# A one-core AdaLN block (linear attention and a routed FFN) whose hardware loops mark their closing branch at the top of each turn

## The chip, the cores and the metric

The kernel runs on one core of a Trainium2 chip. A core has five engines with an instruction stream each: PE (TensorE, matmuls), DVE (VectorE), ACT (ScalarE), POOL (GpSimd) and SP (SyncE, which only issues DMAs here). Each stream is read by a sequencer, which executes branches, register arithmetic and semaphore waits itself and hands the rest to its engine. [...] The metric is the time on the device in microseconds (us), lower is better; three runs of the kernel before gave 885.35, 885.83 and 888.04, median 885.83.

## The reference

Eight sequences of 512 tokens with 256 channels pass one transformer block. A small matrix product of `silu(c)` gives six modulation rows per sequence. Cut to what matters:

```python
mod = (silu(c) @ wmod).reshape(8, 6, 1, 256)
sa, ca, ga, sb, cb, gb = (mod[:, i] for i in range(6))   # ga, gb kept away from zero
h = layernorm(x) * (1 + ca) + sa
q, k, v = split(h @ w_qkv)                # 16 heads of 16; RoPE on q and k; elu(.) + 1
# causal linear attention: running sums of k v^T and of k, quotient at each token
x = x + ga * (attention(q, k, v) @ w_out)
h = layernorm(x) * (1 + cb) + sb
probs = softmax(h @ router_w.T); topv, topi = top_k(probs, 2)
# each token: two of 8 experts, gelu(h @ w1[e]) @ w2[e], weighted by normalised topv
x = x + gb * moe(h)
```

## The kernel before, in words

The kernel is written engine by engine: each engine has one Python function that writes out its own stream, and no scheduler reorders anything. It has three stages.

**Attention stage (to about 415 us).** The 4096 tokens are 32 chunks of 128, four chunks for each of the 8 sequences. A list for each engine (`ORDER_PE`, `ORDER_DVE` and so on) names the steps of a chunk in the order in which the engine issues them, each with a lag in chunks, so that an engine works on several chunks in a turn. `steps_a` writes the stream: the first two sequences (eight chunks) unrolled, then a hardware loop `Fori(2, B - 1)` over five sequences with four chunks to a turn, then the last sequence and the lags unrolled. Beside the attention this stage splits the FFN's weights into two half-precision parts (`L567` on DVE is the low part), and it computes the router's logits.

**Routing stage (to about 460 us).** The top two experts, the place of each token in its expert's list, and the tables of indices are computed once, without a loop.

**FFN stage (from about 460 us).** The chosen (token, expert) pairs fill 71 blocks of 128 rows. For each block POOL gathers rows (`L864`, `L866`), PE computes the hidden layer (`L1310`, `L1312`) and the output (`L1326`, `L1328`), ACT and DVE do the gelu and the splitting, and POOL adds the result to the output by a scattered DMA (`L881`). `steps_c` writes the stream: eight blocks unrolled, then a hardware loop `Fori(1, MAXB // UC)` of seven turns with eight blocks each, then the rest unrolled. SP has no part in this stage and no such loop.

A hardware loop closes with a register addition and a compare-and-branch back to its top, on each engine's sequencer apart: four taken branches and a fifth that falls through in the attention stage, six and a seventh in the FFN stage. The loop's counter lives in a register, and the first thing of a turn is a register operation that copies it (an `ISA` row of line `L328` or `L338` in the order, `FUSED_REGOPS` in the trace). Nothing synchronises the engines at a loop's end.

The order of the work at the top of a turn, on which the prediction speaks: in the attention loop DVE begins with the statistics of the next rows of `x` (`L439`, then `L445`), and its last work before the branch is the quotient `attn` (`L540`). PE begins with the transposes of `attn` (`L1168`). In the FFN loop PE reads the experts of its eight blocks from memory (`L1293`, a load into a register and its decoding), then transposes (`L1160`); DVE begins with the sum of the two output parts (`L692`), for which it waits for ACT's copy (`ra`, `L894`).

Of the kernel before, what the change touches and what calls it, by code (L numbers as in the profile page):

```python
# [35 lines left out]
B, S, D = 8, 512, 256  # L36
# [12 lines left out]
MAXB = (2 * T + E * (P - 1)) // P  # L49
UC = 8  # L50
# [59 lines left out]
def adaln_block(nc, x, w_qkv, w_out, router_w, w1, w2, c_in, wmod, rope_cos, rope_sin, out):  # L110
    ctx = ExitStack()
    with ctx:
# [208 lines left out]
        def steps_a(eng, step, order, after=None, when=0):  # L321


            for c in range(2 * CPB):
                step(At(0, c, CPB))
                if c == when and after:
                    after()
            with eng.Fori(2, B - 1) as b:  # L328
                for c in range(CPB):
                    step(At(b, c, CPB))  # L330
            for c in range(CPB + max(lag for _, lag in order)):
                step(At(B - 1, c, CPB))

        def steps_c(eng, step):

            for c in range(UC):
                step(At(0, c, UC))
            with eng.Fori(1, MAXB // UC) as b:  # L338
                for c in range(UC):
                    step(At(b, c, UC))  # L340
            for c in range(MAXB % UC + LAG_C):
                step(At(MAXB // UC, c, UC))
# [51 lines left out]
        def _(dve):  # L394
# [167 lines left out]
            def weights_low(m):  # L562
# [6 lines left out]
                last.then_inc(a_["wlo"], 1)  # L569

            steps_a(dve, steps_of(ORDER_DVE, {
                "st": first_stats, "mv": lambda m: mean_var(m, 0, "st", "mv"),
                "ve": steadied, "nb": offset, "hlo": h_rest, "vlo": v_low,
# [114 lines left out]
            def step_c(a):  # L688
# [23 lines left out]
                if a.inside(MAXB):  # L712
# [5 lines left out]
                    for g, ready, done in ((0, "gA", "glA"), (1, "gB", "glB")):  # L718
# [4 lines left out]
                            .then_inc(c_[done], 1)  # L723

            steps_c(dve, step_c)


        @block.gpsimd
        def _(pool):
# [75 lines left out]
            def rotated(m):  # L805
                wait(pool, a_["rope"], m.n + 1)
                g.tensor_tensor(ra[:, :], ra[:, :], rb[:, :], ALU.add).then_inc(a_["R"], 1)

            steps_a(pool, steps_of(ORDER_POOL, {
                "rs": root,  # L810
                "xm": lambda m: modulated(m, h[:, :], mod_a, 1, ALU.mult, "xn", s_moda, "xm"),
# [60 lines left out]
            def step_c(a):  # L872
# [4 lines left out]
                if m.inside(MAXB):  # L877
# [5 lines left out]
                                         compute_op=ALU.add).then_inc(s_sc, 16)  # L883

            steps_c(pool, step_c)
            pool.wait_ge(s_sc, 16 * MAXB)


        @block.scalar
        def _(act):  # L890
# [120 lines left out]
            def weights_high(m):  # L1011
                wait(act, s_w[m.p], 16 * (m.pairs + 1))
                copy(piece(m, 0, 0), staged(m, 0), WS)
                copy(piece(m, 0, 1), staged(m, 1), WS).then_inc(a_["whi"], 1)

            steps_a(act, steps_of(ORDER_ACT, {
                "xn": first_normalised, "hhi": h_high, "vhi": v_high, "exp": relu_exp, "shi": stack_high,
                "qTs": q_copy, "kTs": k_copy, "sh0": lambda m: scores_high(m, 0), "sh1": lambda m: scores_high(m, 1),
# [17 lines left out]
            def step_c(a):  # L1036
# [7 lines left out]
                if a.inside(MAXB):  # L1044
# [4 lines left out]
                    for g, ready, done in ((0, "sA", "gA"), (1, "sB", "gB")):  # L1049
# [5 lines left out]
                            .then_inc(c_[done], 1)  # L1055

            steps_c(act, step_c)


# [408 lines left out]
```

## Time and profile before

| | value |
|---|---|
| median of three runs | 885.83 us (885.35 to 888.04) |
| the profiled execution, whole | 888.29 us |
| its span, first to last instruction | 886.5 us |
| granted TensorE clock, mean over the span | 0.936 of full |
| busy: PE, DVE, ACT, POOL | 718.6, 693.5, 603.6, 569.9 us |
| one turn of the attention loop | 45.3 to 46.0 us |
| one turn of the FFN loop | 44.8 to 45.0 us, one of 48.8 us |

The page lists busy time by engine, then the span in 40 slices. Register, branch and semaphore instructions are not busy time; they run on the sequencers, which the trace marks by a q behind the engine's name (DVEq, PEldq). [...]

### The profile page before, as it was taken

To read this page: it belongs to the slowest core of one execution; us is meant where nothing else is said; L and a number is where in the kernel's file an instruction comes from. 1 tells how busy PE (TensorE), PEld (TensorE's weight loads), DVE (VectorE), ACT (ScalarE), POOL (GpSimd) and SP (SyncE) were. 2 spreads that over 40 slices of the span, in tenths; PEclk is the share of its full clock that TensorE was granted. 3 is DMA by queue.
4 is the path that set the end of the run, shared out by engine and by line. 5 is a ranking of instruction groups with operands and counts; after the bars stand their busy time and mean duration, and the time that the engine had idled before them with its cause. 6 is when DMAs were issued, how large, how long until landed. Compare 5 with 4: busy or idle time off the path is not lost.

```text
span 886.5 us, 27028 instructions
## 1 busy us (share of the span) xinstructions
PE 718.6 (81%) x8131; PEld 526.6 (59%) x8132; DVE 693.5 (78%) x1597; ACT 603.6 (68%) x1169; POOL 569.9 (64%) x563
## 2 busy tenths in 40 slices
PE   4477777777777777774447999999999999999994
PEld 1245555555555555553125777777776777777773
DVE  3589999999999999974974777787876777777773
ACT  2488888888888888862005767676765676767763
POOL 5457777777777777753633667666765666666632
PEclk7799999999999999975557999999999999999998
DMA  5123343434233333311011433333333333333320
GB/s 193 52 61 106 97 132 96 130 95 130 95 122 94 107 107 115 101 45 49 6 44 53 71 63 71 68 67 71 71 69 54 71 69 71 70 71 69 69 40 1
DMA packets 53814, 70.23 MB, mean 79 GB/s; under 512 B 8984, under 2 KB 44200, under 8 KB 53760
## 3 DMA queue, kind: packets, MB, share of 16 engines
q0 software_dynamic: 18176, 27.06, 16.5%
q1 hardware_dynamic: 35568, 42.45, 15.2%
q8 instruction: 32, 0.52, 0.2%
q14 instruction: 22, 0.18, 0.1%
q10 hardware_dynamic: 16, 0.02, 0.0%
HBM read 48.34 MB, written 22.07 MB: 79 GB/s over the span
## 4 chain that ended last, share of the span: by engine, by line
PE 50%; DVE 28%; issue 9%; POOL 5%; ACT 3%; another core or an unknown queue 2%; DMA 1%; DVEq 1%; SPq 0%; POOLq 0%; ACTq 0%
PE hidden L1310 14%; PE bank L1326 13%; PE bank L1328 7%; PE hidden L1312 7%; DVE amlo L513 5%; DVE w L567 4%; DVE w1lo_k L567 4%; PE hidden L1115 2%; PE bank L1160 2%; DVE xt L633 1%; DVE feat L507 1%; PE bank L1066 1%; DVE x L554 1%; DVE hT L473 1%
## 5 line engine op out<-in xcount | busy, mean ns | idle before, releaser
L1310 PE MATMUL hidden<-qstT,w1hi_k 128*128 128x256 f16 x1136 | 203.9, 276 | 6.4 <-DVE am L716 5.6
L1312 PE MATMUL hidden<-qstT,w1lo_k 128*128 128x128 f16 x1136 | 198.6, 221 | 1.1 <-issue 1.1
L1326 PE MATMUL bank<-w,amhi 128*128 x568 | 188.9, 380 | 4.8 <-issue 4.1
L1328 PE MATMUL bank<-w,amlo 128*128 x568 | 154.9, 273 | 0.0
L881 POOL DMA_INDIRECT out_dram<-x,si x71 | 120.3, 1694 | 44.6 <-issue 21.5
L722 DVE TENSOR_TENSOR amlo<-am,amhi 128x512 f16<-128x512 f32 x142 | 98.3, 692 | 60.6 <-ACT am L1054 52.4
L1310 PEld LDWEIGHTS hidden<-qstT,w1hi_k 128*128 x1136 | 112.2, 99 | 20.9 <-issue 6.6
L1312 PEld LDWEIGHTS hidden<-qstT,w1lo_k 128*128 x1136 | 112.1, 99 | 3.6 <-issue 2.0
L1053 ACT ACTIVATE amhi<-am 128x512 f16<-128x512 f32 x142 | 88.2, 621 | 14.2 <-DVE am L716 13.2
L1326 PEld LDWEIGHTS bank<-w,amhi 128*128 128x128 f16 x568 | 55.6, 98 | 67.0 <-issue 7.4
L1054 ACT ACTIVATE am<-am 128x512 f32<-128x512 f32 x142 | 87.4, 615 | 0.0
L1115 PE MATMUL hidden<-later,ident_b 128*128 128x512 bf16 x128 | 39.6, 392 | 55.4 <-ACT qstT L894 28.7
L866 POOL DMA_INDIRECT wqlo<-shares,gi x71 | 67.9, 956 | 21.6 <-issue 17.1
L513 DVE SCALAR_TENSOR_TENSOR amlo<-hidden,amhi 128x1024 f16<-128x1024 f32 x64 | 78.0, 1218 | 3.5 <-ACT amhi L986 2.6
L789 POOL TENSOR_TENSOR h<-h,am 128x256 f32<-128x256 f32 x64 | 47.1, 736 | 51.5 <-ACT h L918 45.3
L894 ACT ACTIVATE feat<-hidden 128x512 f32<-128x512 f32 x71 | 42.3, 595 | 53.1 <-PE hidden L1312 42.2
L864 POOL DMA_INDIRECT xt<-ffn_rows,gi x36 | 39.9, 1108 | 54.3 <-DVE x L702 34.9
L986 ACT ACTIVATE amhi<-hidden 128x1024 f16<-128x1024 f32 x64 | 65.6, 1024 | 11.5 <-PE hidden L1123 10.5
L864 POOL DMA_INDIRECT stage<-ffn_rows,gi x35 | 37.9, 1082 | 54.7 <-DVE x L702 40.0
L894 ACT ACTIVATE rb<-hidden 128x512 f32<-128x512 f32 x71 | 42.5, 598 | 37.7 <-PE hidden L1312 32.5
L789 POOL TENSOR_TENSOR h<-h,mod_b 128x256 f32<-128x256 f32 x64 | 59.7, 932 | 9.0 <-ACT h L918 8.8
L779 POOL TENSOR_TENSOR rstd<-var,minus_half 128x2 f32<-128x2 f32 x37 | 28.3, 765 | 57.1 <-DVE var L452 57.0
(223 smaller groups left out, 2028.0 us busy)
## 6 DMA issues: line engine op xcount, KB each, us to landing
stage<-in_L_ffn_w_dram SPq DMA_DIRECT2D x32, 512.0 KB, 3.8
xt<-in_L_attn_x_dram SPq DMA_DIRECT2D x32, 128.0 KB, 2.1
out_dram<-x SPq DMA_DIRECT2D x32, 128.0 KB, 1.7
ffn_rows<-h SPq DMA_DIRECT2D x32, 128.0 KB, 1.7
ffn_rows<-am SPq DMA_DIRECT2D x32, 128.0 KB, 1.7
am<-mod_rows SPq DMA_DIRECT2D x16, 128.0 KB, 3.5
mod_b<-mod_rows SPq DMA_DIRECT2D x8, 256.0 KB, 3.9
am<-mod_rows SPq DMA_DIRECT2D x7, 256.0 KB, 3.7
```

The lines of the kernel that those rows point to most:

```text
L513: v.scalar_tensor_tensor(out=amlo[:, g, :, :], in0=hidden[1][:, :, :], scalar=0.0, in1=amhi[:, g, :, :], op0=ALU.max, op1=ALU.subtract)\
L722: v.tensor_tensor(glo[:, a.p, h_], g32[:, a.p, h_], ghi[:, a.p, h_], ALU.subtract)\
L789: g.tensor_tensor(dst, dst, rows[:, bass.ds((m.b % 2) * 2 * D + part * D, D)], op).then_inc(a_[done], 1)
L864: g.indirect_dma_start(xg[q], None, rows_d, bass.IndirectOffsetOnAxis(ap=gi[:, q, 0:1], axis=0)).then_inc(s_g[q], 16)
L881: g.indirect_dma_start(out_rows, bass.IndirectOffsetOnAxis(ap=si[:, m.c % GB:m.c % GB + 1], axis=0), yw[:, m.p, :], None, bounds_check=T - ...
L894: return v.activation(out_, in_, ACT.Copy, scale=scale)
L1053: v.activation(ghi[:, a.p, h_], g32[:, a.p, h_], ACT.Gelu, scale=1.0 / WS)
L1054: v.activation(g32[:, a.p, h_], g32[:, a.p, h_], ACT.Gelu, scale=1.0 / WS)\
L1310: t.matmul(dst.rearrange("p (q n) -> p q n", q=2), w1s[0][k][g][:, w_], both, start=(k == 0), stop=False)
L1312: last = t.matmul(dst[:, P:2 * P], w1s[1][k][g][:, w_], both[:, 0, :], start=False, stop=(k == KT - 1))
L1326: t.matmul(y[:, :], ghi[:, m.p, c_m], w2s[mt // 2][:, bass.ds(w_, 2 * D)], start=(mt == 0), stop=False)
L1328: last = t.matmul(y[:, D:2 * D], glo[:, m.p, c_m], w2s[mt // 2][:, bass.ds(w_, D)], start=False, stop=(mt == MT - 1))
```

## The change

The two loops are opened by another call, which does two things. It names the one engine that the loop runs on, as the method on the engine did before, and it sets `hint_back_edge`. [...] The compare-and-branch and all else stay as they were.

```diff
@@ steps_a @@
-            with eng.Fori(2, B - 1) as b:
+            with nc.Fori(2, B - 1, engines=[eng.engine], hint_back_edge=True) as b:
                 for c in range(CPB):
                     step(At(b, c, CPB))
@@ steps_c @@
-            with eng.Fori(1, MAXB // UC) as b:
+            with nc.Fori(1, MAXB // UC, engines=[eng.engine], hint_back_edge=True) as b:
                 for c in range(UC):
                     step(At(b, c, UC))
```

On DVE, at the top of the attention loop (`L328`; the row above is the quotient of the unrolled part, `L439` computes the address of the statistics' input):

```order
 L540 TENSOR_TENSOR attn<-bank,den 128x256
 L328 UNCONDITIONAL_BRANCH
+L328 BRANCH_PREFETCH_HINT
 L328 ISA
 L439 ISA
```

One instruction has been put between the loop's entry and the copy of the counter; nothing else moved.

On PE, at the top of the FFN loop (`L338`; the row above is the last matmul of the unrolled part, `L1293` the load of the experts):

```order
 L1328 MATMUL bank<-w_3,amlo 128x256
 L338 UNCONDITIONAL_BRANCH
+L338 BRANCH_PREFETCH_HINT
 L338 ISA
 L1293 TENSOR_LOAD wqlo
```

Here too one instruction came in, and the order of the rest is the same. ACT and POOL have the same addition at both loops, SP at the first, so nine places in the code, and executed five times a loop and engine in the attention stage and seven times in the FFN stage.

## Rows read from the trace of the kernel before

**Rows 1.** The page's first part, the busy time of each engine.

```profile
PE 718.6 (81%) x8131; PEld 526.6 (59%) x8132; DVE 693.5 (78%) x1597; ACT 603.6 (68%) x1169; POOL 569.9 (64%) x563
```

**Rows 2.** Busy time by stretch, one row a turn; the header names the columns.

```profile
core 0: us, PE busy (x) PEld busy (x) DVE busy (x) ACT busy (x) POOL busy (x), PEclk, DMA share, GB/s
99.40:145.40 46.00, 34.89 (x546) 25.60 (x544) 42.42 (x88) 39.06 (x75) 34.62 (x36) 1.00 0.36 110
...
558.00:602.90 44.90, 44.28 (x418) 34.26 (x416) 34.68 (x80) 31.62 (x65) 30.11 (x25) 1.00 0.38 71
```

**Rows 3.** DMA queues, 99 to 145 us: queue, kind: packets, MB, share.

```profile
q8 instruction: 4, 0.07, 0.5%
q14 instruction: 4, 0.03, 0.3%
```

**Rows 4.** DMA queues, 145 to 328 us, the whole list.

```profile
q1 hardware_dynamic: 16896, 19.93, 34.7%
```

**Rows 5.** Of the DMA queues, 513 to 558 us.

```profile
q8 instruction: 4, 0.07, 0.6%
```

**Rows 6.** DMA queues, 558 to 831 us, the whole list.

```profile
q0 software_dynamic: 12395, 18.77, 37.6%
```

**Rows 7.** Sequencer rows of L328: ns min/median/max, first and last start.

```profile
L328 DVEq FUSED_REGOPS  x5: 62/63/74, 98.4 to 281.6; - x5
...
L328 DVEq COMPARE_BRANCH  x5: 50/56/67, 144.0 to 327.1; - x5
...
L328 PEldq COMPARE_BRANCH  x5: 76/208/234, 145.4 to 328.0; - x5
```

**Rows 8.** The chain of waits, 142 to 150 us: start, length, what.

```profile
143.98 0.06 DVEq L328
...
144.41 0.05 issue
144.46 0.14 DVEq L439
```

**Rows 9.** DVE's timeline, same place; in brackets the idle time before.

```profile
144.05 0.41 DVE L540 TENSOR_TENSOR attn<-bank,den 128x256 f32<-128x256 f32 x1
144.64 0.43 DVE L439 BATCH_NORM_STATS2 st<-xt 128x6 f32 x1 [0.18 <-issue]
```

**Rows 10.** DVE's timeline where the loop falls through, 326.5 to 329 us.

```profile
327.12 0.41 DVE L540 TENSOR_TENSOR attn<-bank,den 128x256 f32<-128x256 f32 x1
327.45 0.42 DVE L439 BATCH_NORM_STATS2 st<-xt 128x6 f32<-128x256 f32 x1
```

**Rows 11.** The timeline of the other engines, 144.5 to 149 us.

```profile
144.05 1.02 ACT L894 ACTIVATE qstT<-hidden 128x1024 f16<-128x1024 f16 x1
...
146.10 0.70 POOL L779 TENSOR_TENSOR rstd<-var,minus_half 128x2 f32<-128x2 f32 x1 [1.34 <-DVE var L452]
...
147.30 0.38 PE L1168 MATMUL bank<-ident,attn 128*128 128x128 f32 x2
```

**Rows 12.** SP's waits: us in total, times, longest.

```profile
SPq L383 <- POOL h L789: 234.2, 32, 9.7
```

**Rows 13.** PE's branch in the FFN loop, columns as rows 7.

```profile
L338 PEldq COMPARE_BRANCH  x7: 79/218/239, 558.0 to 831.2; - x7
```

**Rows 14.** PE's semaphore checks, 558 to 561 us, as rows 7.

```profile
L107 PEldq EVENT_SEMAPHORE  x2: 51/51/51, 559.2 to 559.5; - x2
```

**Rows 15.** PE's timeline, 557.9 to 561 us.

```profile
558.07 0.27 PE L1328 MATMUL bank<-w,amlo 128*128 x1
...
560.13 0.39 PE L1160 MATMUL bank<-ident,kstT 128*128 128x128 f16 x4
```

**Rows 16.** DVE's timeline at the top of the FFN loop's third turn.

```profile
607.15 0.42 DVE L692 TENSOR_TENSOR ra<-bank,ra 128x256 f32<-128x256 f32 x1 [1.04 <-ACT ra L894]
```

**Rows 17.** The page: instruction queue, and time from issue to landing.

```profile
q8 instruction: 32, 0.52, 0.2%
...
xt<-in_L_attn_x_dram SPq DMA_DIRECT2D x32, 128.0 KB, 2.1
```

## The prediction, made before the changed kernel was run

> **What bounds the kernel now.** I read the page's busy times first, then the windows cut at the loops' turns, then the instruction queues, and last the rows around a turn's end. The busy times [rows 1] show PE at 81% and DVE at 78% of the span, which says little, since they bound different stages. The windows say it [rows 2]: in a turn of the attention loop (46.0 us) DVE is busy for 42.4 us and PE for 34.9; in a turn of the FFN loop (44.9 us) PE is busy for 44.3 us and DVE for 34.7. So what the change does to DVE's stream counts in the attention loop, and what it does to PE's in the FFN loop.
>
> The change aims at code that has to be fetched after a branch. Whether that happens can be read: code comes over queues of the kind "instruction", in packets of 0.52 MB / 32 = 16 KB on the larger one [rows 17]. During the first turn of the attention loop, four such packets land on q8 and four on q14 [rows 3]. During the four later turns, 145 to 328 us, with all the taken branches in it that PE, DVE, ACT and POOL make in this loop after their first, the whole list of queues is one data queue; no code is fetched at all [rows 4]. The FFN loop is the same: four packets on q8 in its first turn [rows 5], and none in the 273 us of the six turns that follow [rows 6]. PE's body is by far the longest: 546 matmuls and 544 weight loads in a turn [rows 2] beside its register work, and even that stays in the core. So no back-edge, neither the first (its target is not fetched again in 145 to 328 us) nor a later one, waits for code.
>
> The branches' own times agree. PE's compare-and-branch takes 208 to 234 ns where it is taken and 76 where it falls through [rows 7]; in the FFN loop it is 218 and 79 [rows 13]. DVE's takes 50 to 67 [rows 7]. None is a microsecond long, as a transfer from memory would make it: the nearest row for that, from issue to landing of a load of x, is 2.1 us [rows 17].
>
> [...] Rows 3 to 6 show a body of over a thousand PE instructions turning without a fetch. [...]
>
> **What the change costs, part by part.** What comes in is one sequencer instruction at the top of every turn. Nothing is removed, and no DMA, wait or matmul is moved.
>
> *DVE, attention loop.* Here a turn's top lies on the chain of waits: the branch for 0.06 us, the end of `attn`, 0.05 of issue, then 0.14 of the address arithmetic of L439, and the statistics [rows 8]. The sequencer is the later one, since `attn` starts at 144.05 and takes 0.41, and the statistics begin at 144.64 after 0.18 us of idle time put down to issue [rows 9]. Thus an instruction more is not hidden on this engine. Its price is not in the trace of before. The nearest row is the counter's copy on the same sequencer, 62 to 74 ns of duration [rows 7]; the bounds are 0 (it vanishes in another step's shadow) and, for one that takes as long as the address arithmetic with the gap ahead of it, 0.14 + 0.05 = 0.19 us [rows 8]. I take 0.10, the copy plus a gap of some 0.04. The loop has five tops (one entered, four branched to): 5 x 0.10 = +0.5 us, between 0 and +0.95.
>
> *The same branch, if the hint makes it cheaper.* Between the start of `attn` and that of the statistics lie 144.64 - 144.05 = 0.59 us where the branch is taken [rows 9], and 327.45 - 327.12 = 0.33 where it falls through [rows 10]. A taken branch and what comes with it (the copy of the counter among it) thus costs DVE 0.26 us. That is all that there is to win: 4 x 0.26 = 1.0 us, if a hinted branch cost nothing. I take 0, since the target's code is there without it.
>
> *The other engines in the attention loop: nothing.* ACT's branch lies beside a copy of 1.02 us [rows 11]. POOL then waits 1.34 us for DVE anyway. PE's branch is at 145.4 [rows 7], and the first matmul of the new turn, the transpose of `attn`, at 147.30 [rows 11]: 1.9 us of issued matmuls cover it. SP waits 234.2 us in all for POOL's rows [rows 12]. If this cover were gone, each would pay the same 0.1 us a turn, and the wait in which it ends is another engine's.
>
> *PE, FFN loop: nothing.* The branch is at 558.0 [rows 13] while matmuls go on, as the one at 558.07; the new turn's first transpose starts at 560.13 [rows 15]. Its sequencer makes its checks for it at 559.2 to 559.5 [rows 14], so it is 560.1 - 559.3, about 0.8 us, ahead of the engine, after the copy, the load of the experts and their decoding. A hint of 0.1 us leaves 0.7. DVE's first step there waits 1.04 us for ACT's copy [rows 16] in the turn shown. If the hint were not hidden in this loop, seven tops at 0.10 would add 0.7 us, at 0.19 1.3 us.
>
> Sum: +0.5 us, bounds -1.0 and 0.95 + 1.3 = +2.3. The profiled execution took 888.29 us, 1.8 more than its span of 886.5 and 2.5 more than the median of the runs, 885.83. The sum is made on the span, where the turns are; it is set on the median: 885.83 + 0.5 = **886.3 us**, with its own range from 884.8 to 888.1.
>
> **Rivals.**
>
> *The hinted branch gets cheap.* PE's branch shows 208 ns against 76, so there is something about a taken branch that isn't a fetch. For: this difference and DVE's 0.26 us. Against: PE's is covered [rows 15], so only DVE's part counts. It gives -1.0 + 0.5 = -0.5, 885.3 us. [...]
>
> *The hint is wrong once a loop.* It announces a taken branch in the last turn too, where the loop falls through. If the sequencer then lacks the code behind the loop, that engine waits for it, up to the 2.1 us of a load [rows 17]: on DVE at 327 us the whole, on PE at 831 us 2.1 - 0.7 = 1.4. It gives 0.5 + 2.1 + 1.4 = +4.0, 889.8 us. Against: the code behind a loop had come in before its first turn was over, as no packet falls between 145 and 328 us [rows 4].
>
> *The hint fetches what is there.* It could start a transfer of the target in each turn without looking, into the place of code that the body still needs. The sequencer would then wait at the branch or at a later line. That decides once the wait is longer than the engine's lead, 0.7 us on PE and nothing on DVE. With 2.1 us a wait: DVE 4 x 2.1 = 8.4, PE in the FFN loop 6 x 1.4 = 8.4, sum with the hint itself 17.3, 903.1 us; slower. For: something has to be done at a hint, and a body that brought in four packets of 16 KB [rows 3] may leave little spare room. Against: the loops run at present without a single fetch, and a fetch ahead has a turn of 45 us to land in.
>
> *The hint does nothing at all*, not even cost: 885.8 us, told from the forecast by no measurement of the time.
>
> **How the numbers follow.** The forecast with the case of no effect: 0.75 (886.3). Cheap branches 0.10 (885.3). Wrong once a loop 0.07 (889.8). Fetching what is there 0.06 (903.1). The last 0.02 is for a gain that no row shows. A measurement of this kernel can tell about 0.3% from no change, 2.7 us here: below 883.2 is faster, above 888.5 slower. Faster takes the 0.02, and 0.03 for the chance that shifted starts change the one long turn or the stretch between the loops. Slower takes the 0.06, most of the 0.07, and 0.02 for the same shifts: 0.14. The rest, 0.81, is the same. The range reaches from 884.2, below the cheap branches, to 889.6, close to the case of the fall-through.
>
> **What would show each step.** A new sequencer row at L328 and L338, five and seven times, gives the price of the hint. The instruction queues between the first turn's end and the loop's end stay empty, and q8 at 32 packets; more packets would speak for the last rival. DVE's idle time ahead of L439 rises from 0.18 us to about 0.28. PE's compare-and-branch stays at 208 to 239 ns; if it falls to 80 the first rival holds. The attention turns grow by 0.1 us of 45.8 and the FFN turns not. I am wrong if code is fetched in a later turn, if idle time appears right behind a loop's last turn, or if any turn changes by half a microsecond.

## The result: slower by 1.8%, and the profile after

| | before | after |
|---|---|---|
| median of four runs each | 886.93 us (885.35 to 891.35) | 903.83 us (899.94 to 906.54) |
| profiled execution, whole | 888.29 us | 901.86 us |
| its span | 886.5 us | 900.0 us |
| granted clock, mean | 0.936 | 0.923 |

The ratio is 1.018, with an interval of 1.012 to 1.024. The forecast was 886.3 us in 884.2 to 889.6. The time measured lies far outside, on the slow side.

The page's busy times say little again: the counts of instructions are those of [rows 1], DVE is 1.4 us below, and PE 12 us above. PE's surplus is no new work, as its count is the same; by the windows below 4.0 us of it stand between the loops, at a mean clock of 0.80 for 0.81, and 3.2 behind the FFN loop, at 0.90 for 0.93. The hints are in none of these counts. They stand as rows of the sequencers (`PEldq`, `DVEq` and so on), and the whole trace has 27081 instructions for 27028: 53 more, five engines times five turns and four times seven.

```profile
PE 730.5 (81%) x8131; PEld 532.7 (59%) x8132; DVE 692.1 (77%) x1597; ACT 604.5 (67%) x1169; POOL 569.9 (63%) x563
```

**Where the time went.** I cut both traces at PE's compare-and-branches. First, before: the stretch from the last branch of the attention loop to the first of the FFN loop, and the stretch from the FFN loop's end to the program's. Columns as rows 2.

```profile
328.00:558.00 230.00, 171.02 (x1794) 123.18 (x1793) 171.99 (x472) 124.65 (x244) 134.59 (x136) 0.81 0.26 63
831.20:886.50 55.30, 43.48 (x391) 32.27 (x388) 33.90 (x74) 30.06 (x61) 22.32 (x16) 0.93 0.19 30
```

The same two stretches after, and between them one turn of the FFN loop:

```profile
328.90:563.90 235.00, 175.01 (x1797) 125.20 (x1796) 170.58 (x473) 125.11 (x244) 134.69 (x136) 0.80 0.25 62
...
563.90:609.40 45.50, 44.91 (x417) 34.38 (x416) 34.69 (x80) 31.63 (x65) 29.84 (x25) 1.00 0.36 67
...
837.60:900.00 62.40, 46.66 (x388) 33.74 (x386) 32.65 (x71) 29.51 (x60) 21.05 (x16) 0.90 0.18 27
```

The span's 13.5 us are then: +0.9 up to the end of the attention loop, +5.0 behind it, +0.5 in the second to seventh turn of the FFN loop, +7.1 behind that. Of the 5.0 us, 4.4 lie ahead of the FFN loop's entry (185.1 us from the branch to it before, 189.5 after) and the rest in its first turn. So 11.5 of 13.5 us lie where a loop has just fallen through. The FFN turns hide something in their sum: five of the six grew from about 44.9 to 45.5 us, and the one long turn was 46.2 instead of 48.8. That long turn is there in every profiled execution, between 45.9 and 48.9 us, with the hint and without it. What sets it is open. So this pair of profiles shows too little of the turns' cost: the six turns took 273.7 to 275.8 us in the four profiled kernels with the change's hint on PE in this loop (the change twice, `ffn_only`, `pe_only` below), and 270.7 to 273.2 in the three that leave PE's loop as it was (before, `attn_only`, `rest_only`), on average about 2 us less.

**Code that comes one turn too late.** DMA queues after, 99 to 145 us, the attention loop's first turn (columns as rows 3):

```profile
q8 instruction: 3, 0.05, 0.4%
q14 instruction: 1, 0.01, 0.1%
```

Before it was four and four [rows 3]. That a queue of the kind "instruction" carries code is my reading of its name; for it speaks that such a packet falls into waits for issue shown below, of 3.94 and 3.07 us on PE and 3.1 on DVE. The packet of q8 that is gone is the turn's last. Before, from 140 to 145 us, one is there; after, from 140 to 145.7, none is:

```profile
q8 instruction: 1, 0.02, 1.2%
```

From 145 to 328 us nothing is fetched, as before [rows 4]. The same in the first turn of the FFN loop, from 1 to 2 us before its entry to its end: before (511 to 558 us)

```profile
q8 instruction: 5, 0.08, 0.7%
q14 instruction: 3, 0.02, 0.2%
```

and after (517 to 564 us), with nothing on q14:

```profile
q8 instruction: 4, 0.07, 0.6%
```

The page has 32 packets and 0.52 MB on q8 before and after [rows 17]. So I read it as the same code, whose last piece, which lies behind the loop, no longer comes ahead: before, it lands in 552 to 554 us, ahead of the branch at 558.0; after, in 840 to 842 us, behind the last branch. PE's timeline behind the FFN loop shows it; the branch was at 837.6 us:

```profile
839.50 0.27 PE L1310 MATMUL hidden<-qstT,w1hi_k 128*128 128x256 f16 x1
839.61 0.22 PE L1312 MATMUL hidden<-qstT,w1lo_k 128*128 128x128 f16 x1
843.77 0.37 PE L1310 MATMUL hidden<-qstT,w1hi_k 128*128 128x256 f16 x1 [3.94 <-issue]
843.94 0.31 PE L1312 MATMUL hidden<-qstT,w1lo_k 128*128 128x128 f16 x1
844.04 0.42 PE L1310 MATMUL hidden<-qstT,w1hi_k 128*128 128x256 f16 x1
844.26 0.31 PE L1312 MATMUL hidden<-qstT,w1lo_k 128*128 128x128 f16 x1
844.36 0.42 PE L1310 MATMUL hidden<-qstT,w1hi_k 128*128 128x256 f16 x1
```

PE stops in the middle of a block's matmuls, 3.94 us long, and waits for nothing that the profile shows ("issue"). In 840 to 843 us the queue list has the one packet on q8 (`q8 instruction: 1`), as the cause should have, and `pe_only` has one in its wait of 3.07 us too. Before, no wait of PE put down to issue in this stretch is longer than 0.5 us. The wait costs more than its length: behind these 3.9 us, in which PE was busy for 0.03, the granted clock is 0.50.

```profile
839.80:843.70 3.90, 0.03 (x1) 0.00 (x0) 2.31 (x7) 0.59 (x3) 2.79 (x3) 0.98 0.39 53
843.70:847.00 3.30, 3.23 (x21) 2.66 (x22) 0.16 (x1) 0.60 (x1) 2.25 (x2) 0.50 0.42 89
```

A pair of `L1310` and `L1312` then takes 0.32 us (844.04 to 844.36) where 0.22 to 0.23 us do in the blocks at a granted clock of 1.00; ten pairs in 3.3 us make another 1.0 us. Before, PE waited 0.49 us for issue ahead of the `L1326` that closes this block, and after it no longer does, so the block ends 4.5 us later and not 4.9: the first `L1326` comes 10.41 us behind the branch where it came 5.89 us behind it.

DVE and ACT wait behind the exits too. Waits put down to issue behind the attention loop (329 to 420 us: total, times, longest), then behind the FFN loop (837 to 900 us):

```profile
DVE x L554 <- issue: 3.1, 1, 3.1
```

```profile
POOL stage L864 <- issue: 7.5, 1, 7.5
...
PE hidden L1310 <- issue: 3.9, 1, 3.9
...
DVE kstT L680 <- issue: 2.2, 1, 2.2
ACT ra L894 <- issue: 1.7, 1, 1.7
```

In DVE's wait at `L554` (356 to 359.3 us) two packets fall on q14. Before, DVE has no such wait in the first stretch and none over 0.7 us in the second; POOL's at `L864` is 1.9 us and ACT's 0.2. The kernels below with the hint on some engines tell whose waits these are. With PE left out (`rest_only`) the waits of DVE and ACT are still there, 3.0 us at `L554` and 1.9 at `L680` on DVE, 1.8 at `L894` on ACT: they are their own. POOL's isn't: it is 1.9 us with the hint on POOL and not on PE, and 6.9 with the hint on PE alone, so it follows PE's wait. Behind the attention loop PE waits as well, 1.39 us at `L1137`:

```profile
332.85 0.25 PE L1137 MATMUL bank<-state,qstT 128*128 128x34 f16 x4 [1.39 <-issue]
```

**Inside the turns.** The hint's row and the branch's on PE in the FFN loop, and on DVE in the attention loop (columns as rows 7):

```profile
L338 PEldq BRANCH_PREFETCH_HINT  x7: 36/36/41, 518.5 to 792.2; - x7
...
L338 PEldq COMPARE_BRANCH  x7: 87/235/256, 563.9 to 837.6; - x7
```

```profile
L328 DVEq BRANCH_PREFETCH_HINT  x5: 39/39/61, 98.7 to 282.5; - x5
...
L328 DVEq COMPARE_BRANCH  x5: 55/61/90, 144.5 to 328.0; - x5
```

A hint takes 31 to 39 ns (medians), and the branch behind it is no cheaper: 235 ns against 218 [rows 13].

### The profile page after: what moved, and what is told of

Same layout as the page of the kernel before. It is cut to its first block, busy times and chain, and to the rows that moved or that the text cites. A ratio compares the mean times of both kernels' runs of the same rounds, so it can differ in the third digit from the quotient of the medians.

```text
span 900.0 us, 27081 instructions
## 1 busy us (share of the span) xinstructions
PE 730.5 (81%) x8131; PEld 532.7 (59%) x8132; DVE 692.1 (77%) x1597; ACT 604.5 (67%) x1169; POOL 569.9 (63%) x563
## 4 chain that ended last, share of the span: by engine, by line
PE 51%; DVE 22%; issue 11%; POOL 6%; ACT 5%; DMA 3%; SPq 1%; DVEq 1%; POOLq 0%; ACTq 0%
PE hidden L1310 14%; PE bank L1326 13%; PE hidden L1312 7%; PE bank L1328 7%; DVE amlo L513 4%; DVE w L567 3%; DVE w1lo_k L567 2%; POOL h L789 2%; DMA stage<-in_L_ffn_w_dram 2%; PE hidden L1115 2%; PE bank L1160 2%; DVE xt L633 1%; PE bank L1066 1%; PE bank L1068 1%; PE hidden L1123 1%
## 5 line engine op out<-in xcount | busy, mean ns | idle before, releaser
L1310 PE MATMUL hidden<-qstT,w1hi_k 128*128 128x256 f16 x1136 | 209.4, 278 | 8.9 <-DVE am L716 4.9
L1312 PE MATMUL hidden<-qstT,w1lo_k 128*128 128x128 f16 x1136 | 203.1, 222 | 0.0
L1326 PE MATMUL bank<-w,amhi 128*128 x568 | 188.6, 379 | 4.4 <-issue 4.2
L881 POOL DMA_INDIRECT out_dram<-x,si x71 | 120.4, 1696 | 45.1 <-issue 20.2
L1310 PEld LDWEIGHTS hidden<-qstT,w1hi_k 128*128 x1136 | 112.9, 99 | 26.3 <-issue 9.7
L1312 PEld LDWEIGHTS hidden<-qstT,w1lo_k 128*128 x1136 | 112.8, 99 | 2.2 <-issue 0.3
L1326 PEld LDWEIGHTS bank<-w,amhi 128*128 128x128 f16 x568 | 55.6, 98 | 66.9 <-issue 7.1
L864 POOL DMA_INDIRECT stage<-ffn_rows,gi x35 | 38.3, 1094 | 60.0 <-DVE x L702 41.1
L864 POOL DMA_INDIRECT xt<-ffn_rows,gi x36 | 40.2, 1117 | 54.3 <-DVE x L702 34.9
L986 ACT ACTIVATE amhi<-hidden 128x1024 f16<-128x1024 f32 x64 | 65.5, 1023 | 13.5 <-PE hidden L1123 12.6
L894 ACT ACTIVATE feat<-hidden 128x512 f32<-128x512 f32 x71 | 42.2, 595 | 47.9 <-PE hidden L1312 40.4
L894 ACT ACTIVATE rb<-hidden 128x512 f32<-128x512 f32 x71 | 42.4, 598 | 45.4 <-PE hidden L1312 34.7
L789 POOL TENSOR_TENSOR h<-h,mod_b 128x256 f32<-128x256 f32 x64 | 59.1, 924 | 11.5 <-ACT h L918 7.8
```

Of the source, the lines that this page charges most:

```text
L789: g.tensor_tensor(dst, dst, rows[:, bass.ds((m.b % 2) * 2 * D + part * D, D)], op).then_inc(a_[done], 1)
L864: g.indirect_dma_start(xg[q], None, rows_d, bass.IndirectOffsetOnAxis(ap=gi[:, q, 0:1], axis=0)).then_inc(s_g[q], 16)
L881: g.indirect_dma_start(out_rows, bass.IndirectOffsetOnAxis(ap=si[:, m.c % GB:m.c % GB + 1], axis=0), yw[:, m.p, :], None, bounds_check=T - ...
L894: return v.activation(out_, in_, ACT.Copy, scale=scale)
L1310: t.matmul(dst.rearrange("p (q n) -> p q n", q=2), w1s[0][k][g][:, w_], both, start=(k == 0), stop=False)
L1312: last = t.matmul(dst[:, P:2 * P], w1s[1][k][g][:, w_], both[:, 0, :], start=False, stop=(k == KT - 1))
```

## The experiments

The theory after the result: the hint, standing at the loop's top, turns the fetching ahead away from the code behind the loop, and the engines pay for it at the exit; beside it the sequencer's extra work delays PE at the top of an FFN turn. Rivals: the hint as one more instruction costs the time; or the closing branch's target is fetched again and again; or one engine or one loop alone pays. Each kernel had five rounds beside the kernel before on its own chip, whose medians were 888.08 (the first four kernels), 887.55 (the next four) and 891.10 us (the last two).

**Loop by loop.**

```diff
 attn_only: with nc.Fori(2, B - 1, ..., hint_back_edge=True) as b:
            with nc.Fori(1, MAXB // UC, ..., hint_back_edge=False) as b:
 ffn_only:  False at the first, True at the second
```

> The change in the attention loop alone. Theory A: the loop's five turns cost 0.9 us as in the profile of the change, the stretch behind it 189.5 us instead of 185.1, the FFN turns and the end as before: +5.3 us, 0.6% over before. The rival that the whole loss belongs to the FFN loop and its phase: no more than 1 us.

> The change in the FFN loop alone. Theory A: attention turns and the stretch between the loops as before; the turns 45.4 us instead of 44.9 (+3.9 over seven), the end 62.4 us instead of 55.3: +11 us, 1.2% over before. Together with the attention loop alone it adds up to the change.

Attention loop alone: 893.28 us, ratio 1.005 (1.003 to 1.006). FFN loop alone: 896.97, 1.008 (1.006 to 1.011). The stretch behind the loop that is hinted grows, the other doesn't. Behind the attention and behind the FFN loop, first with the hint in the attention loop alone, then in the FFN loop alone:

```profile
328.40:563.50 235.10, 174.55 (x1796) 125.44 (x1795) 169.72 (x472) 125.15 (x245) 134.72 (x136) 0.80 0.25 62
836.00:891.10 55.10, 43.35 (x391) 32.26 (x388) 33.45 (x72) 29.82 (x61) 21.89 (x16) 0.94 0.19 30
```

```profile
333.60:563.50 229.90, 170.72 (x1796) 122.87 (x1795) 171.49 (x472) 124.80 (x245) 135.67 (x136) 0.82 0.26 64
839.30:900.90 61.60, 46.44 (x389) 33.67 (x386) 32.96 (x71) 29.69 (x60) 21.36 (x16) 0.91 0.17 27
```

The two losses, 5.2 and 8.9 us of median, add up to 14.1, beside the change's 16.0 in the second group (below). The profiled execution of `ffn_only` was the slowest of its six, 902.64 us, and the expected 11 us for it were too many.

**An instruction that announces nothing, and one that is right every time.** The builder lets the announced outcome stand in a register. In `never` it says "not taken" in every turn, in `register` "taken" in all turns but the last.

```diff
 turns(..., mode), first in the body on each engine:
+    never:    mark_branch_hint_location(hint=other)        # other holds 1: not taken
+    register: reg_alu(other, count, end - 1, ALU.is_ge)    # 1 in the last turn
+              mark_branch_hint_location(hint=other)
```

> The same instruction at the same place on every engine and loop, but with its outcome in a register that always says not taken, so that nothing is fetched in another order. Theory A (the code behind each loop is not fetched ahead, and every engine waits for it when the loop falls through; the place in the stream costs PE about 0.55 us a turn in the FFN loop): code packets fall as before, four on q8 between 99 and 145 us, the stretch between the loops is back at 185 us and the one after the second loop at 55 us; the FFN turns stay at 45.4 us; the span is 886.5 + 0.9 + 3.9 = 891, some 0.5% over before. Theory B (an instruction more costs nothing, and all of the 17 us come from the armed hint): the FFN turns are back at 44.9 us and the time equals that of before.

> The hint's outcome is computed at the top of each turn: taken, but in a loop's last turn not taken. It costs one register instruction more. Theory A: in the last turn the next code is fetched in order again, so no engine waits behind a loop; the stretches behind the loops are 185 and 55 us again, and what is left is the price of two instructions a turn, 1 to 8 us (888 to 895 in all). If the hint armed in earlier turns had thrown out code for good, or if an announced branch cost time by itself, the waits behind the loops would stay, and the time would be 903 or more.

`never`: 888.58 us, 0.9998 (0.998 to 1.002). The instruction is there in every turn and costs nothing that the time can show. I had expected turns of 45.4 us in the FFN loop from the bare instruction; the ordinary ones were 44.9 to 45.3, so the instruction's own time is not the whole of the turns' growth. It is a part: the way from PE's branch to the first `L1326` of a turn, on which the last experiment rests, is 6.20 to 6.30 us here, 6.11 to 6.17 before and 6.28 to 6.35 after the change. In the attention loop's first turn, which this execution reached 3.3 us later, the code comes as before (103 to 149 us):

```profile
q8 instruction: 4, 0.07, 0.6%
q14 instruction: 4, 0.03, 0.3%
```

`register`: 891.31 us, 1.004 (1.002 to 1.006). Now code is fetched in the last turn of the attention loop, 284 to 330 us (q8's packet in 324 to 326), a turn in which no other of these kernels fetches any:

```profile
q8 instruction: 1, 0.02, 0.1%
q14 instruction: 3, 0.02, 0.2%
```

and the stretches behind the loops are back at 229.0 and 55.2 us. The announcement is heard, then: told at the top of the last turn that the loop will fall through, the sequencers here fetched one packet on q8 and three on q14 before they left it. What is left, 3.2 us of median, must be in the turns; in the profiled execution the ordinary FFN turns are 45.1 to 45.8 us. This bounds the turns' part of the loss from above and doesn't measure it, since the kernel has a register instruction more in each turn than the change: at most about 3 us are the turns', the rest the exits'.

**Engine by engine.**

```diff
 pe_only:   hint_back_edge=eng is nc.tensor       # at both loops
 rest_only: hint_back_edge=eng is not nc.tensor
```

> The hint on PE alone, in both loops. Theory A (each engine pays behind the loop for its own missing code): PE's wait at 330 us, about 1.5 us, and its wait in the first block behind the FFN loop, 4 to 5 us, stay; the waits of the others at 356 to 364 us and at 856 to 872 us go. If PE's own sequencer is what makes the FFN turns longer, they are 45.5 us as in the change; if it is the others' lateness, 44.9 us. Sum +1.5 + 4.5 + (0 or 3.9) = 6 to 10 us, 0.7 to 1.1% over before.

> The hint on DVE, ACT, POOL and SP and not on PE. Theory A: code packets on the larger queue fall as before (one at 141 us); behind the attention loop +3 us, behind the FFN loop +2 to 3 us, +0.5 for DVE's turns in the attention loop: +6 us, 0.7% over before, and 45.0 us a turn in the FFN loop if PE's sequencer alone is what lengthens them.

PE alone: 895.00 us, 1.007 (1.004 to 1.010); the others alone: 894.54, 1.009 (1.006 to 1.012). Behind the two loops, PE alone, then the others alone:

```profile
333.50:564.20 230.70, 172.72 (x1796) 123.91 (x1795) 170.88 (x472) 124.80 (x245) 136.27 (x136) 0.82 0.25 64
838.10:898.20 60.10, 45.72 (x389) 33.57 (x386) 33.27 (x71) 29.57 (x61) 21.35 (x16) 0.88 0.18 28
```

```profile
329.10:563.20 234.10, 175.04 (x1794) 124.82 (x1793) 170.80 (x472) 124.75 (x244) 134.43 (x136) 0.80 0.25 63
833.90:891.40 57.50, 45.54 (x390) 33.08 (x388) 32.73 (x72) 29.83 (x61) 21.71 (x16) 0.94 0.18 29
```

Against 230.0 and 55.3 before, PE adds 0.7 and 4.8 us, the others 4.1 and 2.2; the sums are 4.8 and 7.0, for 5.0 and 7.1 in the changed kernel. So each stretch is set mainly by the engine that bounds it: behind the attention loop DVE's wait at `L554` counts (3.04 us in `rest_only`, no wait for issue there in `pe_only`), and PE's own is nearly free; behind the FFN loop PE's counts (3.07 us in `pe_only`). The packets go the same way. In the first attention turn, q8 brings three with the hint on PE alone and q14 four; with the hint on the others alone it is four and one. So here q8 is PE's queue, q14 the others'. The FFN turns grow with PE alone (45.4 to 45.7 us) and not with the others alone (44.8 to 45.2).

**The same hint, later.**

```diff
 late: in the body, after all steps and before the counter's addition and the branch:
+    mark = eng.mark_branch_hint_location()               # says "taken", in every turn
```

> The hint on every engine and loop, armed, but as the last thing of the turn, one register addition ahead of the branch. [...] Theory A: nothing is missing behind a loop; 185 and 55 us for the two stretches as before, code packets as before (four on q8 between 99 and 145 us); left is the price of one instruction a turn, at most 2 us: within 0.3% of before. If an armed hint itself, and not the order of fetching, made the waits, they would stay: 899 us or more.

889.33 us, 1.0005 (0.998 to 1.003). It is as wrong in the last turn as the change's hint, and its cost can't be told from nothing: behind the loops 230.0 and 55.2 us, and in the first attention turn (99 to 145 us) four packets on q8 and four on q14, as before. Where the hint stands decides, not that it is wrong once: at the end of the first turn the code behind the loop has already come (the last packet of q8 fell in 140 to 142 us, before as well as in `late`, the branch at 145.4 [rows 7] and 145.3, the first late hint on PE at 145.1). With the hint at the top it had not. No kernel has the hint in the middle of a turn, so from where on it costs is not shown.

**The change once more.**

> The change itself once more, beside the parts on one chip: 1.3% (the sum of its two loops, measured apart: 0.46 + 0.82) to 1.8% (its first measurement) over before. Nearer to 1.3% the loops' costs add; at 1.8% they do more together.

903.50 us, 1.015 (1.010 to 1.019), against 1.018 (1.012 to 1.024) on the first chip. The size holds within the intervals; whether the costs of the two loops simply add is not decided. The profiled execution of this kernel has the loss in the same places: 237.0 us from the attention loop's last branch to the FFN loop's first, and 61.3 us behind the FFN loop, against 230.0 and 55.3 before.

**The top of an FFN turn.** To see whether PE's sequencer sets the first block of a turn, I took its longest step out of it, with and without a hint on PE in this loop.

```diff
 early_load (L1292), PE:
-                if a.c == 0 and a.inside(MAXB):
-                    digits = pe.value_load(block_e[0:1, bass.ds(a.b, 1)], ...)
+                if load_ahead(pe, block_e, a) and a.inside(MAXB):   # copies AHEAD_REG[0] to [1] at a.c == 0,
+                    digits = pe.snap(AHEAD_REG[1], ...)             # loads the next turn's [0] at a.c == 4
 early_hint: the same, and hint_back_edge=eng is nc.tensor at the FFN loop
```

> No hint. On PE the load of a turn's experts (L1293) is issued in the middle of the turn before, behind its fourth block, into a register that is copied at the top. That takes the load (about 0.30 us) and its decoding (about 0.2) out of the stretch between the branch and the first block's matmuls. Theory A' (PE's sequencer, not its engine, sets the time of the first block of an FFN turn, so what stands at the top costs at least its own length): that block falls from 6.5 to 6.8 us towards 5.46, a turn from 44.9 to 44.0 or 44.4, and the time by 3 to 7 us, 0.4 to 0.8% under before. If the 0.8 us lead of the sequencer covered the top, as the prediction had it, nothing changes.

> The kernel with the early load, and the hint on PE in the FFN loop alone. Theory A': with some 0.5 us of work taken off the top, the hint's 0.11 us still stands in a stretch that the sequencer sets, so the turns grow by 0.1 to 0.6 us over the early load's; if by less than 0.05 the lead now covers it. PE's wait behind the loop, 4 to 5 us, is there in any case. Against before: 0 to +5 us.

`early_load`: 889.80 us for 891.10, 0.997 (0.995 to 0.999), a little better than both kernels, but less than the 0.4 to 0.8% expected. `early_hint`: 894.43, 1.004 (1.002 to 1.006), 4.6 us more than `early_load` for the hint on one engine in one loop. In the profiled executions 4.4 us lie behind the loop (59.1 us for 54.7) and 1.5 in the six turns. PE's timeline at the third turn's top (the second branch), the first transpose and the first `L1326` of the turn, before:

```profile
605.06 0.39 PE L1160 MATMUL bank<-ident,kstT 128*128 128x128 f16 x4
...
608.97 0.39 PE L1326 MATMUL bank<-w,amhi 128*128 x1 [0.58 <-DVE x L702]
```

after the change:

```profile
611.23 0.39 PE L1160 MATMUL bank<-ident,kstT 128*128 128x128 f16 x4
...
615.69 0.39 PE L1326 MATMUL bank<-w,amhi 128*128 x1 [0.58 <-issue]
```

and `early_load`:

```profile
610.01 0.39 PE L1160 MATMUL bank<-ident,kstT 128*128 128x128 f16 x4
...
613.22 0.39 PE L1326 MATMUL bank<-w,amhi 128*128 x1 [0.18 <-issue]
```

The branches before these rows are at 602.86, 609.36 and 607.84 us, so the first `L1326` comes 6.11, 6.33 and 5.38 us behind its branch, with `early_hint` 5.61. In the other turns of the loop these distances return to within 0.07 us, so I take them to be set by PE's sequencer: in each of them the first of its two register operations for this matmul begins 0.57 to 0.59 us before it. The row of before names DVE, but its `x` had ended 0.59 us earlier, and the other turns of before put this wait down to issue. In between the pairs of `L1310` and `L1312` come every 0.16 us at first and about every 0.22 later; I read 0.16 as the engine's pace and 0.22 as the sequencer's, once its lead is gone. Before, the first eleven pairs come at 0.16 and the rest at 0.22; after the change the first four (611.45, 611.62, 611.78, 611.95 at their `L1310`s); with `early_load` all sixteen. On this reading the engine eats up the lead of its sequencer in this block, and from there each delay of the sequencer is PE's. The whole growth of an ordinary turn lies in this block: from its first transpose to the next block's it takes 6.5 to 6.8 us before and 7.1 to 7.3 after, and the blocks behind it start every 5.46 us in both, but for one in a turn that takes up to 0.25 us more.

## Why the prediction was wrong, point by point

- **What bounds the kernel, and the branches: right.** No turn but the first fetches code, before and after [rows 4, 6], and the taken branch keeps its 0.2 us. The first rival fell, as the hinted branch isn't cheaper (235 ns for 218), and so did the third (the hint fetches again what is there): no packet lies in 145 to 328 us. That the third gave 903.1 us, close to the measured 903.8, is chance; it puts the loss into every turn, and it lies behind the loops.
- **DVE, attention loop, 0.10 a turn: inside its bounds, and no more can be said.** DVE's idle time ahead of `L439` went from 0.18 [rows 9] to 0.22 us, less than forecast, and the loop's end came 0.9 us later for +0.5. But attention turns differ by more than that between executions: with no hint in this loop (`ffn_only`) they were 45.6 to 46.5 us.
- **PE in the FFN loop, "nothing": wrong.** I took the sequencer's lead of 0.8 us at the first transpose [rows 14, 15] (0.6 by the later of the two checks) for cover. It is none, since the 16 pairs behind it use it up. In place of nothing stands +0.6 us in an ordinary turn, for a delay of 0.22, of which `never` has 0.1. Why the turn grows by more than the delay isn't settled; `early_hint` grew by 0.3 over `early_load` for 0.23. The bound for this case, 0.19 x 7 = 1.3 us, was also too low: the six turns compared above grew by about 2 us.
- **"The hint is wrong once a loop": this is what happened, at a chance of 0.07 and a third of its size.** The step that failed is its "Against": that the code behind a loop had come before its first turn was over, by rows 4 of a kernel without the hint. A trace without the hint can't speak for the order in which code is fetched with it: of the first turn's four packets on q8 and four on q14 three and one are left after, and the last ones are gone.
- **Its price, +4.0, was too small for three reasons.** The waits are 3.1 us on DVE and 3.94 on PE where I took 2.1 and 1.4, after the landing of a load [rows 17]; the code's own landing was not in any row. The granted clock fell behind PE's wait, about 1.0 us more, of which 0.6 are left at the end of the block. And I counted one engine at each loop: behind the FFN loop the others add 2.2 us. Behind the attention loop DVE's wait of 3.1 leaves 1.3 of the 4.4 us without an account.

## What to carry to other kernels

A loop whose turns fetch no code had nothing to gain here from a branch prefetch hint, and one at the loop's top can take away the fetch of the code behind the loop: here 11.5 us at the exits of two loops. Look at the instruction queues in the first turn and at the waits for issue behind the exit, and if a hint is wanted, compute its outcome in a register or put it late (1.004 and 1.0005 here, for 1.015 to 1.018 at the top). Before a step on a sequencer is called hidden, follow its lead through the next block: cover that is used up further on is no cover.

## What the hardware showed that I had not expected

- With code no longer coming ahead, waits for issue of 1.4 to 3.9 us on PE and of 2.2 to 3.1 us on DVE stood behind the loops; packets of code fall into PE's 3.94 and into DVE's 3.1 us.
- PE's code came on q8 in packets of 16 KB (0.52 MB in 32), that of the others on q14 in packets of about 8 KB (0.18 MB in 22).
- A hint that announces "not taken" left the time alone (0.9998); one that announces "taken", at the top, lengthened the way from PE's branch to the first `L1326` by 0.22 us, six times its own 36 ns. The one that announces "not taken" lengthened it by 0.1, and the branch after "taken" took 235 ns instead of 218; where the rest goes is open.
- What the hint cost hung on its place: 1.015 to 1.018 at the top, 1.0005 at the end of a turn.
